# Half the value loads with a copy by ScalarE and a second bank for the head sums, and a collect folded into the next hop

## What was changed

In the messages step x[src] is loaded into two of the four 32-partition groups instead of four, and ScalarE copies partitions 0 to 63 to 64 to 127 (one activation of 64 x 2048 a chunk, one chunk ahead, placed behind its first copy of a spread tile). VectorE and GpSimd wait for that copy instead of the loads. The head sums get two PSUM banks in place of one, so they wait for the scan of two chunks back; the ring of PSUM tiles for everything else goes from 7 to 6 banks. In TAG, the collect between hop 1 and hop 2 is no longer a step of its own: hop 2 begins with the same 25 gathers, and takes their rows in by 7 parts of up to 4 blocks, each of which is multiplied, added to, stored to the node table and split into its three bf16 parts; the masks and the first one-hot matmuls are laid between the parts. In all hops the gathered rows have three buffers instead of two; a first hop stores its table first, loads the first groups, and loads the rest once these have landed. The collect after hop 2 stays a step of its own.

```diff
--- before.py
+++ after.py
@@ -1644,15 +1644,16 @@
 
 
 
+
     a = m.a
     DEEP = 3
     PIECES = ((0, 2), (2, 6), (8, 6), (14, 6), (20, 6))
     PW = 6 * W
-    RING = 7
+    RING = 6
     with Step(nc, f"gat_messages{layer}") as st:
         sb, ps = st.sb, st.ps
         s = st.sems("state_zeroed", *[f"values_loaded{k}" for k in range(DEEP)], "shifted", "alpha_made",
-                    "first_made", "rest_made", "second_made", "third_made", "parts_moved0", "parts_moved1", "w_loaded", "w_ready",
+                    "first_made", "rest_made", "second_made", "third_made", "parts_moved0", "parts_moved1", "w_loaded", "w_ready", "doubled",
                     "spread", "spread_copied", "own_turned", "own_copied", "weighted", "weighted_pool", "heads_added", "scanned", "sums_turned", "sums_copied",
                     "sums_stored0", "sums_stored1")
         xr = [sb(f"values{k}", [128, Q, FW]) for k in range(DEEP)]
@@ -1663,7 +1664,7 @@
         sc = [sb(f"sc{k}", [128, G, W]) for k in range(2)]
         ob = [sb(f"ob{k}", [128, R, DS]) for k in range(2)]
         ps_a = [ps(f"a{k}", [128, FW]) for k in range(RING)]
-        ps_m = ps("m", [128, G, W])
+        ps_m = [ps(f"m{k}", [128, G, W]) for k in range(2)]
         NT = 2 * Q
         POOLS = (1, 4, 6)
         NP = len(POOLS)
@@ -1708,7 +1709,7 @@
                 k = c % DEEP
                 after(sp, s["weighted"], (c - DEEP + 1) * NV)
                 after(sp, s["weighted_pool"], (c - DEEP + 1) * NP)
-                for h in range(4):
+                for h in range(2):
                     sp.dma_start(xr[k][32 * h:32 * h + 32, :, :], g.values[c].rearrange("(q f) e -> f q e", f=D)).then_inc(s[f"values_loaded{k}"], 16)
 
             def move(p):
@@ -1777,11 +1778,11 @@
                 if c == 0 and half == 0:
                     pe.wait_ge(s["w_ready"], 1)
                 if half == 0:
-                    after(pe, s["scanned"], c)
+                    after(pe, s["scanned"], c - 1)
                 for q in range(Q):
                     t = half * Q + q
                     wait_weighted(pe, c, t)
-                    last = pe.matmul(ps_m[32 * q:32 * q + 32, :, :], wm[:, half, :], wx[t][:, :], start=(half == 0), stop=(half == 1))
+                    last = pe.matmul(ps_m[c % 2][32 * q:32 * q + 32, :, :], wm[:, half, :], wx[t][:, :], start=(half == 0), stop=(half == 1))
                 last.then_inc(s["heads_added"], 1)
 
             def sums(c):
@@ -1822,7 +1823,7 @@
 
             def weigh(c, t):
                 dve.wait_ge(s["spread"], c * NT + t + 1)
-                dve.wait_ge(s[f"values_loaded{c % DEEP}"], 64 * (c // DEEP + 1))
+                dve.wait_ge(s["doubled"], c + 1)
                 after(dve, s["heads_added"], 2 * (c - 1) + t // Q + 1)
                 dve.tensor_tensor(wx[t][:, :], slot(c, t)[:, :], xr[c % DEEP][:, t % Q, :], ALU.mult).then_inc(s["weighted"], 1)
 
@@ -1830,7 +1831,7 @@
                 dve.wait_ge(s["heads_added"], 2 * c + 2)
                 after(dve, s["sums_turned"], c - 1)
                 after(dve, s["scanned"], c)
-                scan_groups(dve, m, sc[c % 2], ps_m, sc[1 - c % 2], c).then_inc(s["scanned"], 1)
+                scan_groups(dve, m, sc[c % 2], ps_m[c % 2], sc[1 - c % 2], c).then_inc(s["scanned"], 1)
 
             for p in range(2):
                 shifted(p)
@@ -1890,6 +1891,11 @@
             for p in range(2):
                 raise_(p)
                 second(p)
+            def double(c):
+                act.wait_ge(s[f"values_loaded{c % DEEP}"], 32 * (c // DEEP + 1))
+                act.activation(xr[c % DEEP][64:128, :, :], xr[c % DEEP][0:64, :, :], ACT.Copy).then_inc(s["doubled"], 1)
+
+            double(0)
             for c in range(C):
                 for p in range(2, len(PIECES)):
                     if c == PIECES[p][0] - 6:
@@ -1898,6 +1904,8 @@
                         second(p)
                 for t in POOLS:
                     take_spread(c, t)
+                    if t == POOLS[0] and c + 1 < C:
+                        double(c + 1)
                 take_own(c)
                 if c >= 1:
                     take_sums(c - 1)
@@ -1908,7 +1916,7 @@
             for c in range(C):
                 for x, t in enumerate(POOLS):
                     pool.wait_ge(s["spread_copied"], NP * c + x + 1)
-                    pool.wait_ge(s[f"values_loaded{c % DEEP}"], 64 * (c // DEEP + 1))
+                    pool.wait_ge(s["doubled"], c + 1)
                     after(pool, s["heads_added"], 2 * (c - 1) + t // Q + 1)
                     pool.tensor_tensor(wx[t][:, :], wide[x][:, :], xr[c % DEEP][:, t % Q, :], ALU.mult).then_inc(s["weighted_pool"], 1)
 
@@ -2607,16 +2615,22 @@
 PAIRS = C // 2
 
 
-def tag_hop_step(nc, m, table, name, x):
-
-    AHEAD = 3
+def tag_hop_step(nc, m, table, name, x, collect=False):
+
+
+
+    AHEAD, DEEP = 3, 3
+    parts_of = [slice(b, min(b + G2, BN)) for b in range(0, BN, G2)] if collect else [slice(0, BN)]
+    K = len(parts_of)
     with Step(nc, name) as st:
         sb, ps = st.sb, st.ps
-        s = st.sems("table_stored", "table_made", "part_made", "state_zeroed", "src_rows0", "src_rows1", "rows_weighed",
+        s = st.sems("table_stored", "table_made", "part_made", "state_zeroed", *[f"src_rows{k}" for k in range(DEEP)], "rows_weighed",
                     "groups_loaded0", "groups_loaded1", "places_loaded0", "places_loaded1", "weights_loaded0", "weights_loaded1",
                     "mask_made", "mask_used", "picked", "selected", "reduced", "pick_weighed", "gathered", "scanned",
-                    "sums_turned", "sums_copied", "sums_stored0", "sums_stored1")
-        rows = [sb(f"rows{k}", [128, R, D]) for k in range(2)]
+                    "sums_turned", "sums_copied", "sums_stored0", "sums_stored1",
+                    "edge_loaded", "crossed", "collected", *[f"last_rows{k}" for k in range(K)])
+        edge = sb("edge", [R - 1, D])
+        rows = [sb(f"rows{k}", [128, R, D]) for k in range(DEEP)]
         wrows = [sb(f"wrows{k}", [128, R, D]) for k in range(2)]
         grp = [sb(f"grp{k}", [PN, Q, FW], F16) for k in range(2)]
         plc = [sb(f"plc{k}", [128, Q, FW], BF16) for k in range(2)]
@@ -2635,7 +2649,9 @@
 
         @block.sync
         def _(sp):
-            sp.dma_start(m.table.rearrange("(p b) f -> p b f", b=BN), x).then_inc(s["table_stored"], 16)
+            table_rows = m.table.rearrange("(p b) f -> p b f", b=BN)
+            if collect:
+                sp.dma_start(edge[:, :], m.sums[EP - R:EP - 1, 0:D]).then_inc(s["edge_loaded"], 16)
 
             def load_groups(i):
                 after(sp, s["mask_made"], (i - 1) * G1)
@@ -2655,10 +2671,22 @@
                 sp.wait_ge(s["sums_copied"], c + 1)
                 sp.dma_start(m.sums_chunks[c], ob[c % 2][:, :]).then_inc(s[f"sums_stored{c % 2}"], 16)
 
-            for i in range(2):
-                load_groups(i)
-                load_places(i)
-                load_weights(i)
+            if collect:
+                load_groups(0)
+                load_places(0)
+                load_weights(0)
+            for k, bs in enumerate(parts_of):
+                if collect:
+                    sp.wait_ge(s["collected"], k + 1)
+                sp.dma_start(table_rows[:, bs, :], x[:, bs, :]).then_inc(s["table_stored"], 16)
+            if not collect:
+                load_groups(0)
+                sp.wait_ge(s["groups_loaded0"], 16)
+                load_places(0)
+                load_weights(0)
+            load_groups(1)
+            load_places(1)
+            load_weights(1)
             for i in range(1, PAIRS + 1):
                 if i + 1 < PAIRS:
                     load_groups(i + 1)
@@ -2672,23 +2700,49 @@
 
         @block.gpsimd
         def _(pool):
-            pool.wait_ge(s["table_stored"], 16)
+            if collect:
+                for k, bs in enumerate(parts_of):
+                    for b in range(bs.start, bs.stop):
+                        pool.indirect_dma_start(m.rows[:, b, :], None, m.sums,
+                                                bass.IndirectOffsetOnAxis(ap=m.last[:, b:b + 1], axis=0))\
+                            .then_inc(s[f"last_rows{k}"], 16)
+            pool.wait_ge(s["table_stored"], 16 * K)
             for i in range(PAIRS):
-                after(pool, s["rows_weighed"], i - 1)
+                after(pool, s["rows_weighed"], i - DEEP + 1)
                 for r in range(R):
-                    pool.indirect_dma_start(rows[i % 2][:, r, :], None, m.table,
+                    pool.indirect_dma_start(rows[i % DEEP][:, r, :], None, m.table,
                                             bass.IndirectOffsetOnAxis(ap=m.src[:, 2 * i * T + r:2 * i * T + r + 1], axis=0))\
-                        .then_inc(s[f"src_rows{i % 2}"], 16)
+                        .then_inc(s[f"src_rows{i % DEEP}"], 16)
 
         @block.vector
         def _(dve):
             n = [0]
```

(58 more changed lines are left out.)

## What the kernel has to compute

```python
n = 3125; H, C = 8, 32
# GATv2 layer: messages, after the softmax over the edges of a destination
xl = (x @ Wl + bl).reshape(n, H, C)
out = jax.ops.segment_sum(xl[src] * alpha[:, :, None], dst, num_segments=n)
return out.mean(axis=1) + bias
...
# TAG convolution
out = x @ W[0]
h = x
for k in range(1, K + 1):        # K = 2 hops
    msg = h[src] * ew[:, None]
    h = jax.ops.segment_sum(msg, dst, num_segments=n)
    out = out + h @ W[k]
return out + b
```

## Where the time went without the edit

| | before |
|---|---|
| device time, median of 3 | 5062.28 us (5055.18 to 5068.67) |
| the profiled execution: its time, its span | 5044.72 us, 5043.0 us |
| PE, DVE, ACT, POOL busy | 77%, 56%, 21%, 61% |
| mean granted clock of TensorE | 0.865 |
| messages steps, steps with TAG's hops | 3, 4 |
| multiplications of the messages, DVE / POOL | 390 of 682 ns / 234 of 1269 ns |
| gathers of TAG's hops on POOL | 832 of 1033 ns |
| gathers of all collects outside the GAT layers | 150 of 946 ns |

### One profiled run, no edit

The page is one execution under the profiler, slowest core; times in us unless marked ns, Lnnn a source line. Parts: engine busy times, 40 slices in busy tenths (PEclk is TensorE's granted clock), DMA queues, the critical chain, the costliest instruction groups (busy, mean ns, idle before and its releaser), DMA issues. The chain is left out here.

```text
span 5043.0 us, 73748 instructions
## 1 busy us (share of the span) xinstructions
PE 3877.1 (77%) x27512; PEld 1871.6 (37%) x27512; DVE 2833.4 (56%) x5754; ACT 1050.0 (21%) x1834; POOL 3076.9 (61%) x3031
## 2 busy tenths in 40 slices
PE   4498359957689847689847389999599697796895
PEld 4243225432345422445412233333244343343443
DVE  8354256557546557456567378888455353453453
ACT  0022004443224434224333011111000000000000
POOL 7777147735467725477725577663377676476774
PEclk9799579988789979799979589999799798798996
DMA  5243124429434439244348122221143242242431
GB/s 147 52 99 78 29 48 79 79 43 206 101 65 83 75 69 218 61 75 82 67 112 195 35 43 48 49 46 35 41 97 88 65 104 62 70 100 55 101 98 28
DMA packets 722611, 407.10 MB, mean 81 GB/s; under 512 B 521537, under 2 KB 616068, under 8 KB 720724
## 3 DMA queue, kind: packets, MB, share of 16 engines
q1 hardware_dynamic: 630538, 353.31, 29.3%
q0 software_dynamic: 88672, 46.33, 7.7%
q10 hardware_dynamic: 3050, 2.81, 0.2%
HBM read 289.04 MB, written 105.43 MB: 78 GB/s over the span
## 5 line engine op out<-in xcount | busy, mean ns | idle before, releaser
L2763 PE MATMUL tag_hop_ps_p<-tag_hop_mask,tag_pick_table 125*128 125x512 bf16 x4368 | 983.5, 381 | 152.6 <-DVE tag_hop_mask L2702 152.6
L2679 POOL DMA_INDIRECT tag_hop_rows<-node_table,src_ids x832 | 859.5, 1033 | 360.2 <-issue 261.7
L1256 POOL DMA_INDIRECT gat_scores_rows<-node_table,src_ids x864 | 824.2, 954 | 283.5 <-issue 262.0
L2763 PEld LDWEIGHTS tag_hop_ps_p<-tag_hop_mask,tag_pick_table 125*128 125x128 bf16 x4368 | 424.8, 98 | 673.2 <-issue 204.2
L1913 POOL TENSOR_TENSOR gat_messages_weighted<-gat_messages_wide,gat_messages_values 128x512 f32<-128x512 f32 x234 | 293.0, 1269 | 454.4 <-ACT gat_messages_wide L1877 454.3
L2286 POOL DMA_INDIRECT equi_edges_rows<-node_table,src_ids x416 | 410.4, 987 | 181.0 <-issue 123.4
L1273 ACT ACTIVATE gat_scores_bent<-gat_scores_ps_u,gat_bsum 128x512 f32<-128x512 f32 x624 | 378.0, 688 | 403.6 <-PE gat_scores_ps_u L1361 403.6
L2484 DVE TENSOR_TENSOR equi_edges_prod<-equi_edges_ps_g,equi_edges_hidden 128x1024 f32<-128x1024 f32 x312 | 365.9, 1214 | 113.6 <-PE equi_edges_ps_g L2400 110.1
L1346 PE MATMUL gat_scores_ps_p<-gat_scores_mask,gat_scores_table 125*128 125x512 bf16 x1512 | 361.9, 389 | 36.4 <-DVE gat_scores_prod L1464 36.4
L1827 DVE TENSOR_TENSOR gat_messages_weighted<-gat_messages_ps_a,gat_messages_values 128x512 f32<-128x512 f32 x390 | 253.1, 682 | 159.0 <-PE gat_messages_ps_a L1769 153.2
L2809 ACT ACTIVATE tag_hop_ob<-tag_hop_ps_s 128x512 f32<-128x512 f32 x104 | 62.1, 597 | 1220.7 <-PE tag_hop_ps_s L2788 1220.7
(11 more groups left out here) (533 smaller groups left out, 5998.1 us busy)
## 6 DMA issues: line engine op xcount, KB each, us to landing
gat_messages_values<-gat_values SPq DMA_DIRECT2D x312, 256.0 KB
tag_hop_plc<-place_natural SPq DMA_DIRECT2D x52, 512.0 KB
sums_dram<-tag_hop_ob SPq DMA_DIRECT2D x104, 256.0 KB
tag_hop_grp<-group_natural SPq DMA_DIRECT2D x52, 500.0 KB
gat_sums<-gat_messages_ob SPq DMA_DIRECT2D x78, 320.0 KB
gat_scores_starts<-starts_dram SPq DMA_DIRECT2D x78, 256.0 KB
gat_values<-gat_scores_xs SPq DMA_DIRECT2D x78, 256.0 KB
gat_scores_rows<-node_table,src_ids POOLq DMA_INDIRECT x864
```

Source lines behind the costliest of these rows:

```text
L1256: pool.indirect_dma_start(rows[x % DEEP][:, r, :], None, m.table, bass.IndirectOffsetOnAxis(ap=m.src[:, c * T + r:c * T + r + 1], axis=0))\
L2679: pool.indirect_dma_start(rows[i % 2][:, r, :], None, m.table, bass.IndirectOffsetOnAxis(ap=m.src[:, 2 * i * T + r:2 * i * T + r + 1], axi ...
L2763: last = pe.matmul(ps_p[:, q, :], table[:, v, b * 128:(b + 1) * 128], mask[b][:, q, :], start=(b == 0 and v == 0), stop=(b == G1 - 1 and v ...
```

## Forecast, written ahead of the run

Messages chunks were taken as bound by transfers and the VectorE-TensorE loop, TAG by GpSimd's gathers. 75 us from messages plus 17 us from TAG gave 92 us, 5062 to 4970 us; predicted 4972 us, range 4925 to 5015 us.

## On the chip

New time over old: 0.9836, so faster.

The kernel takes 4977.49 us (median of 4 runs, 4969.76 to 4981.28) against 5058.73 us (4 runs, 5052.46 to 5068.67): a ratio of 0.9836, 95% interval 0.9815 to 0.9857, or 81 us less. The profiled execution has a span of 4975.8 us against 5043.0 us, so the two traces show 67 of the 81 us.

What follows compares the result with a forecast made beforehand.

Steps and rivals of the forecast that it cites:

- ScalarE's copy: Messages steps: up to 2.2 us a chunk; fits on ScalarE but delays the tiles for GpSimd, which then ties with the loop.
- 75 from the messages: Messages steps: 78 chunks, each about 1.0 us shorter through halved loads and the second bank, give 75 us.
- 17 from TAG: TAG: gathers set the pace; earlier starts win 6 to 7 us twice, and perhaps 2 us in each first hop.
- The bank's loop: Messages steps: the second bank takes the head sums' first half, 1.07 us, out of VectorE and TensorE's loop; part comes back.
- the loads held the chunks back: Messages steps: transfer engines, 86% busy, were a limit close to the loop; halving the loads makes transfers stop counting.
- the middle of my range: Messages steps: the range expected for a chunk after the change, 5.8 to 6.2 us, against 7.08 us before.
- The 2 us that I gave to each first hop: TAG, two first hops: perhaps 2 us won in each, since fewer loads run beside the table's store.
- Three row buffers bring nothing: TAG hops: a third buffer of gathered rows gains nothing where GpSimd is the limit.

## Looking back

### Why the prediction came out right in time, and where its reasons were wrong

The main cause of the 81 us is the second PSUM bank for the head sums: with the bank (and the shorter ring of PSUM tiles, which was not tried by itself) alone, four loads and no copy, the kernel was 62 us faster, and TAG's part alone gave 30 us. The whole messages change gave 51 us, so the halved loads with ScalarE's copy added nothing to the bank; by the traces they took 12.5 us of it back (568.6 us in the messages steps with the bank alone, 581.1 us with all three). The forecast was 92 us, 75 from the messages and 17 from TAG; the parts measured 51 and 30 us. That the sum fell near is in part luck: one part was 24 us too large and the other 13 us too small.

- **The bank's loop was right, and undersized.** I expected that the first half of the head sums (the matmuls over the first four of the eight heads) leaves the loop of VectorE and TensorE, and that a chunk of the messages falls from 6.40 to between 5.8 and 6.2 us. Undisturbed chunks take 5.4 us, some 5.8. Before, each first half waited 1.80 us for the scan, 133.8 us in all; now the group waits 22.3 us, for GpSimd. The Trainium skill, Perfetto Trace Analysis, section Identifying Performance Opportunities, says that a gap that keeps repeating can mean too few buffers in SBUF or PSUM. The repeated 1.80 us gap and its end with the second bank agree with it. The forecast had no term for TensorE's clock: of 75 chunks, 20 of those over 7 us were at a lower granted clock before, 9 with the bank alone and 4 after. By the 1.64 us between a chunk of 6.39 us and one of 8.03 us, the 11 fewer with the bank alone are worth some 18 of its 62 us (an estimate). Why the clock fell less often was not tried, and so stays open.
- **That the loads held the chunks back was wrong.** I took the mean of 7.08 us against the 6.40 us of one chunk as the price of full transfer engines (share 0.86, 200 GB/s), and gave the halved loads that difference. It was 0.68 of the 1.08 us between 7.08 and the middle of my range, 53 of 84 us in 78 chunks; the 75 us rounds this down. The trace before already spoke against it: a 6.39 us chunk had a transfer share of 1.02 and the full clock, an 8.03 us one a share of 0.75 and a granted clock of 0.79, part of it at the lower of TensorE's two levels, 1.2 in place of 2.4 GHz. Its 29 matmul records took 6.22 us in place of 4.59, which is the whole difference. Two experiments settle it. With two loads, the copy and one bank the share fell to 0.51, as many chunks as before were slow at a lower clock (20), and the kernel was 10 us slower. With four loads and two banks a chunk still took 5.43 us, at 250 GB/s. With one bank the term of the sum for the loads is nil.
- **ScalarE's copy was sized well and its effect too small.** Forecast at 2.2 us at most, it takes 1.91 us. By the Trainium skill, ScalarE: Activation LUTs, section What ACT_TABLE_LOAD costs, an activation with immediate scale and bias takes 186 ns + 0.833 ns for each element of a partition (measured there on tiles of 128 partitions). That gives an estimate of 1.89 us for 2048; the trace's 1.91 us, on 64 partitions, agrees. I judged by the layer's mean, 70.7 of 184 us busy, that it fits and ties with the loop. It does so in most chunks (5.4 and 5.8 us). In the chunks that also make exponentials and pieces of the attention weights it does not: in the kernel after, ScalarE was busy for 7.97 us of a slow chunk of 9.75 us, with this row of work in order (timeline of the kernel after, its lines from the chunk's start):

```profile
1192.33 1.91 ACT L1896 ACTIVATE gat_messages_values<-gat_messages_values 64x2048 f32<-64x2048 f32 x1 [1.27 <-DMA gat_messages_values<-gat_values]
...
1194.27 1.08 ACT L1878 ACTIVATE gat_messages_wide<-gat_messages_ps_a 128x512 f32<-128x512 f32 x2
...
1195.39 0.62 ACT L1888 ACTIVATE gat_messages_ob<-gat_messages_ps_a 128x512 f32<-128x512 f32 x1
...
1195.87 0.87 ACT L1865 ACTIVATE gat_logits<-gat_logits 128x768 f32<-128x768 f32 x1
...
1196.77 0.84 ACT L1868 ACTIVATE gat_messages_parts<-gat_logits 128x768 bf16<-128x768 f32 x1
...
1197.52 0.58 ACT L1878 ACTIVATE gat_messages_wide<-gat_messages_ps_a 128x512 f32<-128x512 f32 x1
1198.12 1.91 ACT L1896 ACTIVATE gat_messages_values<-gat_messages_values 64x2048 f32<-64x2048 f32 x1
```

  The tiles for GpSimd come behind it, and TensorE waits for GpSimd. In this chunk the granted clock fell too, to 0.82, but 14 of the 18 chunks over 7 us had the full clock, so it has no part in them. With the copy cut to a quarter of its columns, the rest left out, the messages change was 32 us faster, 5001.9 to 4969.6 us. So the halved loads do have some worth once two banks are there (548.1 us in the messages steps with the quarter copy, 568.6 us with four loads), and the full copy takes it back (581.1 us). Four chunks a layer of 7.7 to 8.7 us stay with the short copy. Around the start of three of the first layer's ScalarE waited 3.4 to 4.2 us for a store and 1.2 to 1.4 us for loads, behind 12 issues in a row in SyncE's queue; a kernel with these issues elsewhere was not tried, so that they are the cause is not shown.
- **TAG: right in kind, 13 us short.** I expected that GpSimd's gathers set the pace of a hop, that taking the table in by parts starts those of each second hop 6 to 7 us earlier, and that each first hop gains 2 us. The gathers do set the pace. From a collect's last gather to the next hop's first one GpSimd was idle for 13.89 and 13.81 us and is now for 3.98 and 4.66 us: 19 us for the pair, where I had 13. The 2 us that I gave to each first hop did not come: from the first split of the table to the first gather it takes 9.5 us in both kernels.
- **"Three row buffers bring nothing" was the step that failed in TAG.** I read the 261.7 us of "issue", the idle time before 832 gathers, as the plain cost of issuing them. At 0.30 us each they are 250 us; the rest was one wait of 2 to 4 us in each hop for a buffer that was still in use. With two buffers in the new kernel these waits were 1.9 to 5.3 us, and the third buffer was worth 13 us of TAG's 30.

### What to carry to other kernels

A mean time of a loop over its best time is not yet the price of the busiest resource: lay a fast and a slow turn side by side and see whether that resource, or the clock, differs. Then count the slow turns of each kind, since a change can end one kind and bring another. A copy that fits an engine's mean load is judged in the turn where the engine has most other work, and a cheap double buffer in the loop that repeats a wait comes first. In a group with many short idle times, multiply the usual one by the count and look for the few long ones in what is left, also where the profile names no one who released them.

### What the runs showed of the hardware

- In this loop, with four loads and two banks, the transfer engines moved 250 GB/s at a share of 1.04 to 1.05 without stretching a chunk of 5.43 us. What waited for transfers was ScalarE, for the stores of its output tiles (150.0 us against 40.7 us before); the waits for the loads came to 9.9 us against 5.5.
- A lower granted clock came without a longer wait within the chunk: in the kernel before, the same 29 matmul records took 4.59 us at the full clock and 6.22 us at 0.79, and TensorE was without a record for 1.80 and 1.81 us. And longer waits came without a lower clock: 14 of the 18 chunks over 7 us of the kernel after had the full one. Chunks over 7 us at a lower clock were 20 of 75 in the kernel before, where matmul records cover 4.59 of the 6.39 us of a fast chunk, and 4 of 75 in the kernel after, where they cover 5.24 of 5.44 us. What brings the clock down was not tried.
